# Context stage of an attention and mixture kernel: the product with the logarithm rows laid over all 128 rows of the array

## The chip, the cores and the metric

One core of one Trainium2 chip runs the whole program. The metric is device time of one execution in microseconds (us); lower is better. TensorE (PE in the rows) multiplies, VectorE is DVE, ScalarE is ACT, GpSimd is POOL, and SyncE (SP, its queue SPq) issues most transfers.

## What is computed

Images are pooled to tokens, joined with text tokens (64 sequences of 228 tokens, width 192), put through an attention layer with 12 heads of 16 columns and 8-bit rounding at every step, and then through a mixture of 16 experts. Only the attention matters here:

```python
q, k, v = fake_quant(to_heads(q)), fake_quant(to_heads(k)), fake_quant(to_heads(v))
scores = jnp.einsum('bhqd,bhkd->bhqk', q, k) / jnp.sqrt(jnp.float32(Dh))
scores = fake_quant(scores)
attn = fake_quant(jax.nn.softmax(scores, -1))
ctx = jnp.einsum('bhqk,bhkd->bhqd', attn, v)
```

## The kernel before

The program is a row of stages, each a block of its own in which the engines run their own instruction streams and meet by semaphores: tokenize, score range, row sum, context, mixer out, route, shared, expert. Nothing of one stage overlaps the next.

**The context stage** (`context_phase`) works on 32 pairs of sequences. For each pair the 12 heads of the two sequences make 8 groups of 3 heads, so there are 256 groups. SBUF rows are cut in four strips of 32: head `(c, j)` has its 16 rows of q and k in strip j, third c. A PSUM buffer of three banks holds a group, one bank a head, 456 columns (two halves of 228), 114 rows high. There are two such buffers.

`scores` builds a group's rounded logits in its PSUM banks by accumulation:

- L1019: 3 products with `step`, 2 rows high (a constant row and the first row of `aux`, the row maxima), 456 columns. The large constant pushes the sum to where float32 rounds to whole numbers.
- L1023: 6 products of k and q, 32 rows high, 228 columns.
- L1026: 3 products with `unround`, 1 row high, 456 columns, which take the large constant off again.
- L1028: 3 products with `terms`, 5 rows high, 456 columns, which add the rows 2 to 4 of the head's strip in `aux`: the logarithm of the row sum in three bf16 parts. `terms` is 0 for the first two rows and 1 for these three.

The three heads of a group always have different j, so their products lie in different strips of the array.

ScalarE then takes the exponential of a whole group (L1073, `cx_a`, int16), VectorE casts it (L1106, `cx_ab`), and `apply` multiplies it with v three groups later: 6 products, 114 rows high, each with 32 output columns (L1043). TensorE's order is: scores of group g+2, apply of group g-3, and so on. The scores of a group wait for the exponential two groups back (`exped`).

**The loads of a pair** are issued by SP in `load`: q, k, four transfers of `aux` rows, v. SP's order is load(i, 1), store(i, 0), load(i+1, 0), store(i, 1), and a `store` waits until VectorE has copied all six chunks of a finished pair out of PSUM (`copy_chunk`, L1092). So the load of the next pair stands behind the store of the last one.

**The constants** are set by VectorE ahead of the loop in `head_constants` (which the row sum stage calls too) and in the block's own first lines; SP waits for them (`constants`) before it issues the first load.

Of the kernel before, what the change touches and what calls it, by code (L numbers as in the profile page):

```python
# [6 lines left out]
BF16 = mybir.dt.bfloat16  # L7
# [14 lines left out]
SEQ = NPATCH + NTXT  # L22
NTOK = BATCH * SEQ
HALF = SEQ // 2
# [16 lines left out]
def sliding(i, s, g, groups):  # L41

    return (i, s, g) if g < groups else (i + s, 1 - s, g - groups)


def turns(engine, pairs, step):


    step(0, 0, True, False)
    with engine.Fori(0, pairs // 2 - 1) as i:  # L50
        step(i, 1, False, False)
        step(i + 1, 0, False, False)
    step(pairs // 2 - 1, 1, False, True)
# [29 lines left out]
def quant_scalars(v, scal, raw_max, unit, scale, factor):  # L83


    def col(k):
        return scal[:, k:k + 1]
    v.drain()
    v.tensor_scalar(col(TMP0), raw_max, 1.0 if unit is None else col(unit), TINY, ALU.mult, ALU.max)
    v.drain()  # L90
    v.tensor_scalar(col(scale), col(TMP0), 1.0 / QMAX, None, ALU.mult)
    v.drain()
    v.reciprocal(col(TMP1), col(scale))
    v.drain()
    v.tensor_scalar(col(factor), col(TMP1), 1.0 if unit is None else col(unit), None, ALU.mult)
    v.drain()
# [598 lines left out]
def head_constants(v, step, unround, aux):  # L695


    v.memset(step[:], 1.0)
    v.memset(unround[:], -4096.0)
    for s in range(2):  # L700
        v.memset(aux[s][:], 12288.0)
    v.drain()
    for j in range(4):
        ins = v.memset(step[32 * j:32 * j + 1], 4096.0)
    return ins

# [224 lines left out]
def context_phase(kit, q16_d, kb_d, vb_d, aux_d, ctx_d):  # L931
# [5 lines left out]
    with ExitStack() as ctx:  # L937
# [3 lines left out]
        aux = [kit.sb(ctx, f"cx_aux{s}", [128, 3, PAIR], BF16) for s in range(2)]  # L941
        step = kit.sb(ctx, "cx_step", [128, SEQ], BF16)
        unround = kit.sb(ctx, "cx_unround", [128, SEQ], BF16)
        terms = kit.sb(ctx, "cx_terms", [128, SEQ], BF16)
        a16 = [kit.sb(ctx, f"cx_a16{b}", [HALF, 3, PAIR], I16) for b in range(4)]
        ab = [kit.sb(ctx, f"cx_ab{b}", [HALF, 3, PAIR], BF16) for b in range(4)]
        cx = [kit.sb(ctx, f"cx_out{s}", [128, 3, 2, SEQ], F32) for s in range(2)]
# [58 lines left out]
        @block.tensor  # L1006
        def _(pe):
            def scores(i, s, g):
                n = 2 * i + s
                if g == 0:  # L1010
                    pe.wait_ge(qk_in[s], 96 * i + 96)
                m = g // 4
                pe.wait_ge(exped, GROUPS * n + g + 1)
                heads = [divmod(3 * (g % 4) + b, 4) for b in range(3)]
                q = slice(m * SEQ, m * SEQ + SEQ)
                both = [s_ps[g % 2][:, b, 0:PAIR] for b in range(3)]
                row = [aux[s][32 * j:32 * j + 5, c, q][:, None, :].to_broadcast([5, 2, SEQ]) for c, j in heads]
                for b, (c, j) in enumerate(heads):
                    pe.matmul(both[b], step[32 * j:32 * j + 2, 0:HALF], row[b][0:2], start=True, stop=False)  # L1019
                for half in range(2):  # L1020
                    a = m * SEQ + half * HALF
                    for b, (c, j) in enumerate(heads):
                        pe.matmul(both[b][:, half * SEQ:half * SEQ + SEQ], kb[s][32 * j:32 * j + 32, c, a:a + HALF],  # L1023
                                  q16[s][32 * j:32 * j + 32, c, q], start=False, stop=False)
                for b, (c, j) in enumerate(heads):
                    pe.matmul(both[b], unround[32 * j:32 * j + 1, 0:HALF], row[b][0:1], start=False, stop=False)  # L1026
                for b, (c, j) in enumerate(heads):
                    mm = pe.matmul(both[b], terms[32 * j:32 * j + 5, 0:HALF], row[b], start=False, stop=True)  # L1028
                mm.then_inc(s_ready, 1)

            def apply(i, s, g):
                n = 2 * i + s
                m = g // 4
                if g == 0:
                    pe.wait_ge(v_in[s], 16 * i + 16)
                pe.wait_ge(cast, GROUPS * n + g + 1 + 4)
                for b in range(3):
                    head = 3 * (g % 4) + b
                    c, j = divmod(head, 4)
                    if j == 0:  # L1040
                        pe.wait_ge(c_copied, 6 * n + 3 * m + c + 1)
                    for half in range(2):
                        mm = pe.matmul(c_ps[(3 * m + c) % 2][32 * j:32 * j + 32, 0:SEQ], vb[s][:, 2 * m + half, head],  # L1043
                                       ab[g % 4][:, b, half * SEQ:half * SEQ + SEQ], start=(half == 0), stop=(half == 1))
                mm.then_inc(applied, 1)

            def step_pair(i, s, first, last):
                for g in range(GROUPS):
                    if not (last and g + 2 >= GROUPS):
                        scores(*sliding(i, s, g + 2, GROUPS))  # L1050
                    if g >= LAG:
                        apply(i, s, g - LAG)
                    elif not first:
                        apply(i - 1 + s, 1 - s, g - LAG + GROUPS)

            pe.sem_inc(applied, PAIRG)
            pe.sem_inc(s_ready, PAIRG)
            scores(0, 0, 0)
            scores(0, 0, 1)
            turns(pe, NPAIR, step_pair)  # L1060
            for g in range(GROUPS - LAG, GROUPS):
                apply(NPAIR // 2 - 1, 1, g)
# [13 lines left out]
        @block.vector  # L1076
        def _(v):
            head_constants(v, step, unround, aux)
            v.memset(terms[:], 1.0)
            v.drain()  # L1080
            for j in range(4):
                ins = v.memset(terms[32 * j:32 * j + 2], 0.0)
            ins.then_inc(constants, 1)
            nc.vector.memset(cmax1[:], 0.0)
            v.sem_inc(cast, 4)
            v.sem_inc(c_copied, 2)
            v.sem_inc(measured, 2)

            def copy_chunk(n, s, chunk):
                m, c = divmod(chunk, 3)  # L1090
                v.wait_ge(applied, GROUPS * n + 4 * m + c + 2 + PAIRG)
                v.tensor_copy(cx[s][:, c, m], c_ps[chunk % 2][:, 0:SEQ]).then_inc(c_copied, 1)  # L1092

            def measure(i, s):
                n = 2 * i + s
                v.wait_ge(c_copied, 6 * n + 6 + 2)
                v.tensor_reduce(cmax[:].rearrange("p (i s) -> p s i", s=2)[:, s, bass.ds(i, 1)], cx[s][:], AX.XYZ, ALU.max,
                                apply_absolute_value=True).then_inc(measured, 1)

            def step_pair(i, s, first, last):  # L1100
                n = 2 * i + s
                for g in range(GROUPS):
                    k = GROUPS * n + g
                    v.wait_ge(exped, k + 1 + 2)
                    v.wait_ge(applied, k - 4 + 1 + PAIRG)
                    v.tensor_copy(ab[g % 4][:], a16[g % 4][:]).then_inc(cast, 1)  # L1106
                    if g < 3 and not first:
                        copy_chunk(n - 1, 1 - s, 3 + g)
                    if g == 3 and not first:
                        measure(*((i, 0) if s else (i - 1, 1)))  # L1110
                    if g == 4:
                        v.wait_ge(cx_out[s], 16 * i + 16)
                    if 4 <= g < 7:
                        copy_chunk(n, s, g - 4)

            turns(v, NPAIR, step_pair)
            for chunk in range(3, 6):
                copy_chunk(NPAIR - 1, 1, chunk)
            measure(NPAIR // 2 - 1, 1)
            v.drain()  # L1120
            v.tensor_reduce(cmax1[:], cmax[:], AX.X, ALU.max).then_inc(cmax_ready, 1)
            v.wait_ge(cmaxg_ready, 1)
            quant_scalars(v, kit.scal, cmaxg[:], U_CTX, S_CTX, C_CTX)
# [1100 lines left out]
def build(nc, A, O):  # L2224

    with ExitStack() as ctx:
# [31 lines left out]
        row_sum_phase(kit, qb_d, kb_d, q16_d, aux_d)  # L2258
        kit.clear_semaphores()
        context_phase(kit, q16_d, kb_d, vb_d, aux_d, ctx_d)  # L2260
        kit.clear_semaphores()
        mixer_out_phase(kit, ctx_d, xt_d, h_d, A["gate_wt"], x2_d, x2t_d, lt_d, O)
# [39 lines left out]
```

## Time and profile before

| what | value |
|---|---|
| median of 3 runs | 5807.23 us (5791.16 to 5816.0) |
| the profiled execution | 5807.1 us, span 5805.3 us |
| TensorE clock granted, mean over the span | 0.718 of full speed |

The profile is of one execution. Times of its rows count from the start of the span. A granted clock of 0.50 is the lower of the engine's two levels (1.2 GHz), 1.00 the upper (2.4 GHz). The context stage runs from about 2283 to 2890 us.

### The profile page before, as it was taken

Reading aid. Unit: us, or ns where it says so; the run is one execution under the profiler, and the core shown is the slowest. Engines: PE = TensorE matmul, PEld = TensorE weight load, DVE = VectorE, ACT = ScalarE, POOL = GpSimd, SP = SyncE. Lnnn points to the kernel's source line nnn. Section 1 sums busy time; section 2 is a strip of 40 time slices with the busy share of each in tenths; the row PEclk is TensorE's granted clock in tenths of the full one; section 3 lists DMA queues with packets and bytes.
Section 4 is the critical chain, followed back from the end, with each engine's and each line's share of the span. In section 5 each row is a group of like instructions: output and inputs, shape, how many; then the busy total and the mean of one; then the engine's idle time right before and its main releaser. Section 6 shows DMA issues by size and latency. Waiting matters only on the chain. (4 is left out here: it accounts for less than half of the span.)

```text
span 5805.3 us, 78444 instructions
## 1 busy us (share of the span) xinstructions
PE 3818.4 (66%) x25875; PEld 2750.9 (47%) x25875; DVE 3618.3 (62%) x4921; ACT 1641.9 (28%) x1966; POOL 1098.9 (19%) x748
## 2 busy tenths in 40 slices
PE   1554456111113774999841742899889999999998
PEld 0332233000002552444310321677689998889898
DVE  4665665899997995333368766777744444444433
ACT  0221212211112994666574210111111111111111
POOL 0000000111112440000000000000045555555554
PEclk8766667555555555555565555999899999999999
DMA  8777774644441331222253540222222323232321
GB/s 240 214 227 219 204 217 142 148 120 120 119 105 47 92 91 37 99 99 99 99 174 87 177 109 1 60 65 63 62 54 43 56 44 56 43 56 43 55 43 26
DMA packets 406115, 588.20 MB, mean 101 GB/s; under 512 B 111484, under 2 KB 336040, under 8 KB 393448
## 3 DMA queue, kind: packets, MB, share of 16 engines
q1 hardware_dynamic: 252008, 481.49, 29.5%
q0 software_dynamic: 102400, 47.31, 5.7%
q10 hardware_dynamic: 51584, 57.61, 3.4%
q8 instruction: 94, 1.54, 0.1%
q14 instruction: 29, 0.24, 0.0%
HBM read 391.92 MB, written 193.78 MB: 101 GB/s over the span
## 5 line engine op out<-in xcount | busy, mean ns | idle before, releaser
L2205 DVE TENSOR_TENSOR ex_h<-ex_u_ps,ex_g 128x456 f32<-128x456 f32 x384 | 242.9, 632 | 602.2 <-ACT ex_g L2166 602.2
L2166 ACT ACTIVATE ex_g<-ex_g_ps 128x456 f32<-128x456 f32 x384 | 211.7, 551 | 1273.9 <-PE ex_u_ps L1769 1273.9
L2079 POOL DMA_INDIRECT out_dram<-ex_o,idx x256 | 471.5, 1842 | 461.7 <-DVE ex_o L2214 403.2
L610 PE MATMUL s_ps<-kb,qb 16*114 16x228 bf16 x1536 | 121.6, 413 | 655.1 <-DVE absmax L630 626.5
L2144 PE MATMUL ex_o_ps<-we_d,ex_h 128*114 128x192 f32 x3072 | 515.5, 328 | 35.0 <-DVE ex_h L2205 35.0
L2144 PEld LDWEIGHTS ex_o_ps<-we_d,ex_h 128*114 128x114 f32 x3072 | 495.9, 178 | 49.8 <-DVE ex_h L2205 44.0
L349 PE MATMUL qv_ps<-xt,w_in_f 96*96 96x456 f32 x512 | 287.4, 726 | 258.7 <-ACT qk L434 229.9
L1073 ACT ACTIVATE cx_a<-cx_s_ps,scalars 114x1368 int16<-114x1368 f32 x256 | 357.1, 1401 | 188.8 <-PE cx_s_ps L1028 187.7
L629 DVE TENSOR_REDUCE rowmax<-s_ps 114x1824 f32 x192 | 393.0, 2047 | 15.1 <-PE s_ps L610 15.1
L610 PEld LDWEIGHTS s_ps<-kb,qb 16*114 16x114 bf16 x1536 | 52.4, 190 | 724.2 <-DVE absmax L630 695.3
L630 DVE TENSOR_REDUCE absmax<-s_ps 114x1824 f32 x192 | 393.0, 2047 | 0.0
L236 DVE TENSOR_REDUCE pooled<-patch_in 112x12 f32<-112x3072 f32 x112 | 371.1, 3344 | 30.3 <-DMA patch_in<-in_patches_dram 30.3
L861 DVE TENSOR_REDUCE rowsum<-rs_e 114x1824 f32 x192 | 376.3, 2041 | 12.7 <-ACT rs_e L844 12.7
L2071 POOL DMA_INDIRECT ex_xg<-x_rows,idx x256 | 321.3, 1255 | 289.0 <-issue 277.3
L844 ACT ACTIVATE rs_e<-rs_s_ps,scalars 114x1824 f32<-114x1824 f32 x192 | 334.9, 1783 | 28.4 <-DVE rowsum L861 16.8
L349 PEld LDWEIGHTS qv_ps<-xt,w_in_f 96*96 96x96 f32 x512 | 105.8, 216 | 421.3 <-ACT qk L434 242.2
L1767 PE MATMUL ex_g_ps<-ex_xt_hi,we_g_lo 96*128 96x456 f32 x768 | 292.7, 381 | 12.0 <-DVE ex_xt_hi L1761 6.6
L1768 PE MATMUL ex_g_ps<-ex_xt_lo,we_g_hi 96*128 96x456 f32 x768 | 285.0, 371 | 0.0
L1768 PE MATMUL ex_u_ps<-ex_xt_lo,we_u_hi 96*128 96x456 f32 x768 | 284.8, 371 | 0.0
L1767 PE MATMUL ex_u_ps<-ex_xt_hi,we_u_lo 96*128 96x456 f32 x768 | 284.0, 370 | 0.0
L1769 PE MATMUL ex_g_ps<-ex_xt_hi,we_g_hi 96*128 96x456 f32 x768 | 283.3, 369 | 0.0
L1769 PE MATMUL ex_u_ps<-ex_xt_hi,we_u_hi 96*128 96x456 f32 x768 | 283.2, 369 | 0.0
(299 smaller groups left out, 7656.5 us busy)
## 6 DMA issues: line engine op xcount, KB each, us to landing
patch_in<-in_patches_dram SPq DMA_DIRECT2D x112, 1344.0 KB, 10.9
qk_columns<-qk ACTq DMA_DIRECT2D x32, 684.0 KB, 4.2
qf<-qk_columns SPq DMA_DIRECT2D x256, 85.5 KB, 3.6
kf<-qk_columns SPq DMA_DIRECT2D x256, 85.5 KB, 3.7
context_t<-cx_out SPq DMA_DIRECT2D x32, 684.0 KB, 3.4
mo_c<-context_t SPq DMA_DIRECT2D x32, 684.0 KB, 4.0
h_tokens<-h ACTq DMA_DIRECT2D x32, 342.0 KB
x_columns<-xt ACTq DMA_DIRECT2D x32, 342.0 KB, 22.0
```

What stands on the lines that cost most here:

```text
L236: v.tensor_reduce(pooled[odd][:, t], xin[:, t].rearrange("p (c x) -> p c x", c=CHAN), AX.X, ALU.add)\
L349: mm = pe.matmul(qv_ps[0:KP, m % 2, 0:PAIR], w_in[0:KP, c, m * KP:m * KP + KP], xt[s][:, c], start=(c == 0), stop=(c == KC - 1))
L629: v.tensor_reduce(out[0], src, AX.X, ALU.max)
L630: v.tensor_reduce(out[1], src, AX.X, ALU.max, apply_absolute_value=True).then_inc(s_used, 1)
L844: act.activation(e32[g % 3][:], s_ps[g % 2][:, :, 0:PAIR], ACT.Exp, scale=kit.scal[0:HALF, S4:S4 + 1]).then_inc(exped, 1)
L861: v.tensor_reduce(out[:, bass.ds(i, 1)], e32[g % 3][:].rearrange("p j (h k) -> p j h k", h=2), AX.X, ALU.add).then_inc(summed, 1)
L1073: act.activation(a16[g % 4][:], s_ps[g % 2][:, :, 0:PAIR], ACT.Exp, scale=kit.scal[0:HALF, S4:S4 + 1]).then_inc(exped, 1)
L1767: pe.matmul(out, w_lo, x_hi, start=first, stop=False)
L1768: pe.matmul(out, w_hi, x_lo, start=False, stop=False)
L1769: return pe.matmul(out, w_hi, x_hi, start=False, stop=last)
L2079: nc.gpsimd.indirect_dma_start(out=out_d, out_offset=bass.IndirectOffsetOnAxis(ap=idx[x][:, q * CH + j:q * CH + j + 1], axis=0), in_=o[k % ...
L2144: mm = pe.matmul(o_ps[:, j // 2, j % 2 * D:j % 2 * D + D], h[s][:, f, j * HALF:j * HALF + HALF], wd[x][:, f], start=(f == 0), stop=(f == F ...
```

## The change

The last of the four products of `scores` is written over the whole height of the array. `terms` becomes a tile of four variants, one for each strip: variant j has ones in rows 32j+2 to 32j+4 and zeros everywhere else. The moving operand is the whole of `aux` (128 rows) in place of the head's 5 rows. So that rows which no transfer writes hold nothing that could harm, `aux` is cleared to 0, and the constant 12288 is written only in row 32j of each strip. As `head_constants` is shared, the row sum stage sets its constants in the same way.

```diff
     for s in range(2):
-        v.memset(aux[s][:], 12288.0)
+        v.memset(aux[s][:], 0.0)
     v.drain()
     for j in range(4):
+        for s in range(2):
+            v.memset(aux[s][32 * j:32 * j + 1], 12288.0)
         ins = v.memset(step[32 * j:32 * j + 1], 4096.0)
...
-        terms = kit.sb(ctx, "cx_terms", [128, SEQ], BF16)
+        terms = kit.sb(ctx, "cx_terms", [128, 4, HALF], BF16)
...
+                every = [aux[s][:, c, q][:, None, :].to_broadcast([128, 2, SEQ]) for c, j in heads]
...
                 for b, (c, j) in enumerate(heads):
-                    mm = pe.matmul(both[b], terms[32 * j:32 * j + 5, 0:HALF], row[b], start=False, stop=True)
+                    mm = pe.matmul(both[b], terms[:, j], every[b], start=False, stop=True)
                 mm.then_inc(s_ready, 1)
...
-            v.memset(terms[:], 1.0)
+            v.memset(terms[:], 0.0)
             v.drain()
             for j in range(4):
-                ins = v.memset(terms[32 * j:32 * j + 2], 0.0)
+                v.memset(terms[32 * j:32 * j + 5, j], 1.0)
+            v.drain()
+            for j in range(4):
+                ins = v.memset(terms[32 * j:32 * j + 2, j], 0.0)
             ins.then_inc(constants, 1)
```

On TensorE the number and the order of the instructions stay as they are, and the output of each product keeps its form; only the height of the operands of L1028 (now L1031) changes. VectorE's stream changes ahead of the loop. In the context stage it was, with the number of operations of a kind behind the x:

```order
L698 MEMSET cx_step 128x228
L699 MEMSET cx_unround 128x228
L701 MEMSET cx_aux 128x1368 x2
L704 MEMSET cx_step 1x228 x4
L1079 MEMSET cx_terms 128x228
L1082 MEMSET cx_terms 2x114 x4
L1084 MEMSET cmax 128x1
```

and is now, in the same place:

```order
L701 MEMSET cx_aux 128x684 x2
L705 MEMSET cx_aux 1x1368 x2
L706 MEMSET cx_step 1x228
L705 MEMSET cx_aux 1x1368 x2
L706 MEMSET cx_step 1x228
L705 MEMSET cx_aux 1x1368 x2
L706 MEMSET cx_step 1x228
L705 MEMSET cx_aux 1x1368 x2
L706 MEMSET cx_step 1x228
L1082 MEMSET cx_terms 128x228
L1085 MEMSET cx_terms 5x114 x4
L1088 MEMSET cx_terms 2x57 x4
```

Eight writes of one row of 1368 elements and four of `terms` came in; the clearing of `aux` is written as words of twice the size, so it has 684 elements in place of 1368. The same eight writes came in ahead of the row sum stage's loop.

## Rows read from the trace of the kernel before

**Rows 1.** Page: busy time, and granted clock in 40 slices of the span.
```profile
PE 3818.4 (66%) x25875; PEld 2750.9 (47%) x25875; DVE 3618.3 (62%) x4921; ACT 1641.9 (28%) x1966; POOL 1098.9 (19%) x748
...
PEclk8766667555555555555565555999899999999999
```
**Rows 2.** Stretches: length, busy us and count of PE, PEld, DVE, ACT, POOL, clock, DMA.
```profile
1830.00:2230.00 400.00, 267.51 (x4608) 198.20 (x4608) 386.27 (x200) 356.66 (x209) 180.61 (x96) 0.50 0.29 85
2300.00:2400.00 100.00, 96.93 (x924) 44.85 (x920) 38.93 (x81) 65.04 (x47) 0.00 (x0) 0.50 0.25 85
2400.00:2500.00 100.00, 95.41 (x906) 43.48 (x903) 39.04 (x81) 63.70 (x47) 0.00 (x0) 0.50 0.28 96
```
**Rows 3.** Page, costliest groups: the context stage's exponential.
```profile
L1073 ACT ACTIVATE cx_a<-cx_s_ps,scalars 114x1368 int16<-114x1368 f32 x256 | 357.1, 1401 | 188.8 <-PE cx_s_ps L1028 187.7
```
**Rows 4.** Timeline of PE, one group and its neighbours: start us, us, line, operation.
```profile
2406.81 0.63 PE L1019 MATMUL cx_s_ps<-cx_aux,cx_step 2*114 2x456 bf16 x3
2407.23 0.59 PE L1023 MATMUL cx_s_ps<-cx_q,cx_kb 32*114 32x228 f16 x6
2407.61 0.59 PE L1026 MATMUL cx_s_ps<-cx_aux,cx_unround 1*114 1x456 bf16 x3
2407.99 0.59 PE L1028 MATMUL cx_s_ps<-cx_aux,cx_terms 5*114 5x456 bf16 x3
2408.51 0.57 PE L1043 MATMUL cx_c_ps<-cx_ab,cx_vb 114*32 114x228 bf16 x6
2409.01 0.63 PE L1019 MATMUL cx_s_ps<-cx_aux,cx_step 2*114 2x456 bf16 x3
```
**Rows 5.** Timeline of PE in the mixer stage: products of 128 rows and 456 columns.
```profile
2948.52 2.51 PE L1252 MATMUL y_ps<-mo_cb,w_out 128*96 128x456 bf16 x6 [0.32 <-DVE mo_cb L1223]
...
2899.47 4.68 PE L1252 MATMUL y_ps<-mo_cb,w_out 128*96 128x456 bf16 x12 [12.11 <-DVE mo_cb L1223]
2905.28 1.35 PE L1252 MATMUL y_ps<-mo_cb,w_out 128*96 128x456 bf16 x6 [1.13 <-DVE mo_cb L1223]
```
**Rows 6.** Timeline at a border between pairs: PE, DVE and SP's queue.
```profile
2420.61 0.63 PE L1019 MATMUL cx_s_ps<-cx_aux,cx_step 2*114 2x456 bf16 x3 [0.49 <-DMA cx_aux<-row_terms]
...
2438.97 0.63 PE L1019 MATMUL cx_s_ps<-cx_aux,cx_step 2*114 2x456 bf16 x3 [0.65 <-DMA cx_aux<-row_terms]
...
2431.77 0.40 DVE L1092 COPY cx_out<-cx_c_ps 128x228 f32<-128x228 f32 x1 [1.39 <-PE cx_c_ps L1043]
...
2432.49 0.37 SPq L989 DMA_DIRECT2D context_t<-cx_out  x1
2433.24 0.36 SPq L977 DMA_DIRECT2D cx_q<-q_scaled  x1
```
**Rows 7.** Waits in the context stage: who, for whom, us in total, times, longest.
```profile
PE cx_s_ps L1019 <- DMA cx_aux<-row_terms: 66.3, 30, 45.4
```
**Rows 8.** Timeline at the start and the end of the context stage.
```profile
2283.88 1.20 DVE L701 MEMSET cx_aux<- 128x1368 bf16 x1 [0.23 <-issue]
2285.31 1.20 DVE L701 MEMSET cx_aux<- 128x1368 bf16 x1 [0.24 <-issue]
2286.66 1.25 DVE L704 MEMSET cx_step<- 1x228 bf16 x4
2287.99 0.25 DVE L1079 MEMSET cx_terms<- 128x228 bf16 x1
2288.37 0.80 DVE L1082 MEMSET cx_terms<- 2x114 uint32 x4
...
2289.28 0.37 SPq L977 DMA_DIRECT2D cx_q<-q_scaled  x1
...
2293.70 0.63 PE L1019 MATMUL cx_s_ps<-cx_aux,cx_step 2*114 2x456 bf16 x3 [45.39 <-DMA cx_aux<-row_terms]
...
2888.11 1.58 DVE L1097 TENSOR_REDUCE cmax<-cx_out 128x1 f32<-128x1368 f32 x1
```
**Rows 9.** Stretches of the mixer and the tokenize stage, same columns as the second group.
```profile
2904.00:2910.00 6.00, 2.85 (x13) 1.31 (x12) 3.30 (x5) 4.64 (x5) 0.00 (x0) 1.00 0.78 265
2911.00:2920.00 9.00, 8.11 (x20) 3.57 (x21) 4.85 (x6) 6.71 (x7) 0.00 (x0) 0.50 0.76 238
...
402.00:408.00 6.00, 0.00 (x0) 0.00 (x0) 5.57 (x14) 1.88 (x4) 0.00 (x0) 0.50 0.33 91
```
**Rows 10.** Timeline of PE in the tokenize stage, the last products ahead of that stretch.
```profile
396.96 2.86 PE L359 MATMUL qv_ps<-w_in_f,xt 96*114 96x192 f32 x16
399.75 1.55 PE L330 MATMUL h_ps<-chan_weights,pooled_t 12*114 12x192 f32 x8
```

## The prediction

> **What bounds the kernel now.** I read the page first for what the program as a whole looks like: TensorE is busy 66% of the span, VectorE 62%, and in the slices that hold the row sum and the context stage the granted clock is 5 tenths, the lower level of 1.2 GHz [rows 1]. Stages don't overlap, so the share of the whole says nothing of the context stage. The view by stretches does: from 2300 to 2500 us TensorE is busy 95 to 97 of each 100 us, VectorE 39, ScalarE 64 to 65, DMA a quarter [rows 2]. TensorE is the bound there, at the low clock. ScalarE is next: 256 exponentials of 1.40 us [rows 3].
>
> Then the timeline of one group [rows 4]. From L1019 at 2406.81 to the next L1019 at 2409.01 a group takes 2.20 us: 0.42 for the `step` products, 0.38 for the scores, 0.38 for `unround`, 0.52 for `terms`, 0.50 for `apply`. Three products of 456 columns take 0.38 us together here. That is what one alone takes: in the mixer stage six products 128 rows high with the same 456 columns take 2.51 us, of which the last ends some 0.6 after its start, so they follow each other at (2.51 - 0.61) / 5 = 0.38 us [rows 5]. So the three heads' low products now run side by side in their strips, for the price of one.
>
> Last, the border between pairs [rows 6]. A pair takes 2438.97 - 2420.61 = 18.36 us where 8 groups would take 17.64; the rest is a wait for the next pair's `aux` rows, 0.49 and 0.65 us at the two borders shown. In all the wait view has 66.3 us in 30 waits, of which 45.4 is the first, ahead of the stage [rows 7]. 32 pairs of 18.36 are 587.5 us; the stage takes 2888.11 - 2293.70 = 594.4 us [rows 8], so 7 us are its two ends.
>
> **The change, part by part.** The sum is made against the profiled execution, 5807.1 us, which stands 0.1 us under the median of 5807.2.
>
> *The product itself.* An operand 128 rows high covers all four strips, so nothing can run beside it: three products one after the other cost 3 x 0.38 = 1.14 us in place of 0.38, plus 0.76 a group [rows 4, 5]. Over 256 groups that is 194.6 us, all of it on the path, as TensorE is the bound and ScalarE (1.40 us) is already waiting in a group of 2.20.
>
> *The changes of form.* Where TensorE goes from strips to products 114 rows high, L1028 to L1043, the step is 0.52 and not 0.38; from there back to strips it is 0.50, where two products of 228 columns in a row are 0.38 [rows 4]. Each change of form costs 0.12 to 0.14 us, and between the three strip forms it costs 0 to 0.04. After the change a group has three such borders, not two: strips to full height, full height to `apply`, which differs now in its output columns alone, and `apply` to strips. No row shows a border of the middle kind. At worst it costs what the others do, 0.13 us, 33 us in all; it may cost nothing; and below nothing is open too, since the weights of `apply` might now be loaded ahead, but then the border that it replaces is the one already paid, so nothing is gained beyond the 0. The new first border has a bound below as well: if full height is entered as cheaply as strips follow strips, 33 us come off again. I take 0.13 for all three, as every border that is shown between unlike forms has that price. The period becomes 2.205 + 0.76 + 0.13 = 3.095 us, that is 0.89 x 256 = +227.8 us.
>
> The Trainium skill bears on this border: "TensorEngine Tiling (Array Packing)", section Key Properties, says that changing the tiling mode, not only the tile, drains the engine. The 0.52 against 0.38 agrees. By that rule the middle border drains too and the sum stays; without it the sum would be 33 us lower.
>
> *The wait at the border of pairs.* The load of a pair is issued behind the store of the pair before. From the first scores of a pair (2420.61) to the end of its chunk copies (2431.77 + 0.40 = 2432.17) is 11.56 us, 5.24 groups; from there through SP's queue and the transfers to the next pair's first product (2438.97) is 6.8 us, which TensorE does not set [rows 6]. With a period of 3.095 the loop through the load takes 5.24 x 3.095 + 6.8 = 23.0 us and 8 groups take 24.8. The wait is hidden, with 1.8 us to spare. That gives back 0.72 us at some 30 borders, -21.6 us. If the cover is missing, that term is 0.
>
> *The constants.* SP issues the first load only after VectorE has set them, so all of it is on the path: L1082 ends at 2289.17, and the load goes out at 2289.28 [rows 8]. Eight writes of one row of 1368 elements are added. A `step` write of one row costs the same 0.31 from start to start (1.25 for four) per 228 elements, and the full tile of `aux` costs 1.20 us, so I take 1.20 for a row and 0.06 to 0.23 between: 10.1 to 11.4 us. Clearing `aux` in words twice as wide halves two writes, -1.2. In the context stage the new `terms` writes and their drain add about 1.0. The same eight writes are made in the row sum stage, whose load waits in the same way. Together 2 x 9.6 + 1.0 = 20 us, between 18 and 22.
>
> *The clock.* This decides the sign. If the engine stays at 0.50, the sum is 5807.1 + 227.8 - 21.6 + 20 = 6033 us. Nothing of the row sum stage's loop or of the stages behind is touched.
>
> **What the rows say of the clock.** Being busy is not enough: the context stage has 95 to 97% and is granted 0.50; row sum, with products of up to 32 rows in all four strips, has 67% and is granted 0.50 [rows 2]. Height matters. In the mixer stage products of 128 rows bring the engine up to 1.00 after twelve of them in a row in 4.68 us [rows 5], or a stretch that is busy 8.11 of 9.0 us [rows 9], and it then stays at 1.00 through idle gaps of 1.13 us. In the tokenize stage TensorE is busy without a gap until 401.3 us, half of the last time with products 12 rows high [rows 10], and by 402 it is at 0.50 [rows 9]. The changed loop has full height for 1.14 us and 114 rows for 0.38 in 3.095, 49% of its time; now it is 0.38 of 2.20, 17%. The stretches ahead of the rises have 90% and more. Zeros in the operands speak neither way: half the rows of the mixer's weights are zero as well (each strip holds 16 rows of a head), and it does rise. So I expect 0.50 throughout, but 49% lies between what stays down and what goes up, and the products of 1 to 32 rows may count for more than their height.
>
> **The rivals.**
>
> *The clock rises (faster).* Everything on TensorE halves, as 0.38 becomes 0.19 in the mixer (1.35 for six, their last one's end included [rows 5]). The period is 3.095 / 2 = 1.55 us, still above ScalarE's 1.40 [rows 3]. But then the load is late: 5.24 x 1.55 + 6.8 = 14.9 us a pair against 12.4 for the groups. 32 x 14.9 + 7 = 484 us for the stage in place of 594.4, and with the constants 5807.1 - 110 + 20 = 5717 us. It decides as soon as the engine comes up and holds through that wait of 2.5 us at each border. For it: busy share near 100%, a tripled time at full height. Against it: the 49% above. If it falls at each border and rises again, the time lies between 5780 and 5960. The Trainium skill has a rule for it, in "TensorE: Matmul & The Clock Gate", section Part 1: the low clock is the default and activity of the engine releases it. Read as busy share alone it would give this rival's 5717, but by that reading the stage would be up already, and the trace has 0.50 at 95%.
>
> *Full height products overlap after all, or the border is hidden.* Then a group stays at 2.20 and only the constants are paid: 5807.1 + 20 = 5827 us. Against it, the 0.38 between the mixer's products [rows 5].
>
> *The borders cost more.* If entering full height also exposes a weight load on each of the three products (some 0.13 each, by the price of a border), two more such steps are 2 x 33 = 66 us: about 6085 us with the wait still hidden.
>
> **How the numbers follow.** Low clock with the prices above: 0.82, between 5807.1 + 194.6 - 33 - 21.6 + 18 = 5965 and 6085 us. Clock up for most of the stage: 0.12, about 5717. Up and down: 0.04, 5780 to 5960. Overlap: 0.02, 5827. The likeliest gives 6033 us; the range 5960 to 6085 holds nearly all of its 0.82, thus 8 in 10, and leaves the rest out. A measurement of this kernel tells about 0.5% from no change, 29 us: faster by more than that 0.14, within it 0.03, slower 0.83.
>
> **What would show it.** In the profile after: the three `terms` products start 0.38 us apart and not 4 ns; the period is 2.96 to 3.10 us; clock 0.50 in all stretches of the stage; the wait of L1019's successor for `aux` is gone but for the first; ScalarE's idle time rises by some 0.9 us a group; the stage grows from 594 to about 800 us; and the first loads of both stages go out some 10 us later. A clock of 1.00 in the stage makes the forecast wrong in sign, and then the waits for `aux` at the borders must have grown to some 2.5 us each.

## The result, and the profile after

| what | before | after |
|---|---|---|
| median | 5802.3 us (4 runs) | 6049.85 us (4 runs, 6045.21 to 6054.02) |
| ratio | 1 | 1.0418, 95% interval 1.0395 to 1.0442 |
| profiled execution | 5807.1 us, span 5805.3 | 6053.1 us, span 6051.3 |
| granted clock, mean | 0.718 | 0.714 |

The change makes the kernel 4.2% slower. The forecast was 6033 us, the sum for the profiled execution; it took 6053. Of all executions reported here one lies far outside the spread of its kernel, 8194.5 us, one of ten of the kernel before with loads ahead of stores; its cause is not known, and it is left out of that ratio.

The page after, its busy and clock rows, answers to [rows 1], and its row of the changed product says how often and how long:

```profile
PE 4057.9 (67%) x25875; PEld 2828.1 (47%) x25875; DVE 3637.9 (60%) x4941; ACT 1642.3 (27%) x1966; POOL 1098.7 (18%) x748
...
PEclk9676667555555555555555555699989999999999
...
L1076 ACT ACTIVATE cx_a<-cx_s_ps,scalars 114x1368 int16<-114x1368 f32 x256 | 358.5, 1400 | 396.6 <-PE cx_s_ps L1031 396.4
...
L1031 PE MATMUL cx_s_ps<-cx_aux,cx_terms 128*114 128x456 bf16 x768 | 355.6, 599 | 0.0
```

ScalarE works as long as before, but waits 396.6 us for TensorE where it waited 188.8 [rows 3]. The stretch view of the stage after (columns as in [rows 2]) shows an engine that is never idle and is granted the lower level throughout:

```profile
2330.00:3110.00 780.00, 780.00 (x5208) 324.11 (x5202) 228.62 (x463) 367.15 (x264) 0.00 (x0) 0.50 0.20 69
```

The timeline of TensorE for one group after, against [rows 4]:

```profile
2504.72 0.63 PE L1022 MATMUL cx_s_ps<-cx_aux,cx_step 2*114 2x456 bf16 x3
2505.14 0.59 PE L1026 MATMUL cx_s_ps<-cx_q,cx_kb 32*114 32x228 f16 x6
2505.52 0.59 PE L1029 MATMUL cx_s_ps<-cx_aux,cx_unround 1*114 1x456 bf16 x3
2506.04 1.39 PE L1031 MATMUL cx_s_ps<-cx_aux,cx_terms 128*114 128x456 bf16 x3
2507.36 0.58 PE L1046 MATMUL cx_c_ps<-cx_ab,cx_vb 114*32 114x228 bf16 x6
2507.86 0.63 PE L1022 MATMUL cx_s_ps<-cx_aux,cx_step 2*114 2x456 bf16 x3
```

A group takes 3.14 to 3.15 us (eight of them 25.2) in place of 2.20. The `terms` products take 1.32 and not 0.52, `unround` before them 0.52 and not 0.38. The border to `apply` is still paid: 1.39 less the last product's 0.585 is 0.81 from the first to the third start, and `apply` begins 0.51 after that, 0.13 more than a product takes. The three starts are not even either. This row of the stage's first group shows two of the three:

```profile
2319.49 1.01 PE L1031 MATMUL cx_s_ps<-cx_aux,cx_terms 128*114 128x456 bf16 x2
```

1.01 less 0.585 is 0.43 between first and second, which leaves 0.38 to the third.

The waits for `aux` at the borders of pairs [rows 7] are gone but for the first one, ahead of the stage:

```profile
PE cx_s_ps L1022 <- DMA cx_aux<-row_terms: 55.5, 1, 55.5
```

And the constants. The first row is that of the kernel before and belongs to [rows 8]; the others are from after:

```profile
2283.15 0.25 DVE L698 MEMSET cx_step<- 128x228 bf16 x1 [34.55 <-PEq L75]
```
```profile
2296.78 0.25 DVE L698 MEMSET cx_step<- 128x228 bf16 x1 [33.79 <-PEq L75]
...
2297.37 1.35 DVE L701 MEMSET cx_aux<- 128x684 uint32 x2
2299.10 1.20 DVE L705 MEMSET cx_aux<- 1x1368 bf16 x1 [0.38 <-issue]
...
2313.61 0.37 SPq L979 DMA_DIRECT2D cx_q<-q_scaled  x1
...
2318.17 0.63 PE L1022 MATMUL cx_s_ps<-cx_aux,cx_step 2*114 2x456 bf16 x3 [55.47 <-DMA cx_aux<-row_terms]
```

From the first memset to the first load it is 16.8 us now and was 6.1, +10.7; in the row sum stage 14.9 against 4.9, +10.0 (first memset and first load, before and after):

```profile
1828.47 0.25 DVE L698 MEMSET rs_step<- 128x228 bf16 x1
...
1833.34 0.37 SPq L759 DMA_DIRECT2D rs_qb<-q_whole  x1
```
```profile
1832.92 0.25 DVE L698 MEMSET rs_step<- 128x228 bf16 x1
...
1847.82 0.37 SPq L761 DMA_DIRECT2D rs_qb<-q_whole  x1
```

The loop, from the first product to the last `cmax`, went from 594.4 to 807.0 us (3125.16 - 2318.17), +212.6. Together that is 233 of the 246 us between the two profiled executions. The remaining 13 lie in stages that the change doesn't touch (4 ahead of row sum, 9 behind the context stage); 13 us are 0.2%, less than single runs of one kernel differ by.

### The profile page after: what moved, and what is told of

Its sections match the earlier page's. It is cut to its first block and busy times, and to the rows that moved or that the text cites. A ratio compares the mean times of both kernels' runs of the same rounds, so it can differ in the third digit from the quotient of the medians.

```text
span 6051.3 us, 78465 instructions
## 1 busy us (share of the span) xinstructions
PE 4057.9 (67%) x25875; PEld 2828.1 (47%) x25875; DVE 3637.9 (60%) x4941; ACT 1642.3 (27%) x1966; POOL 1098.7 (18%) x748
## 5 line engine op out<-in xcount | busy, mean ns | idle before, releaser
L1076 ACT ACTIVATE cx_a<-cx_s_ps,scalars 114x1368 int16<-114x1368 f32 x256 | 358.5, 1400 | 396.6 <-PE cx_s_ps L1031 396.4
L236 DVE TENSOR_REDUCE pooled<-patch_in 112x12 f32<-112x3072 f32 x112 | 371.1, 3343 | 25.2 <-DMA patch_in<-in_patches_dram 25.2
L1031 PE MATMUL cx_s_ps<-cx_aux,cx_terms 128*114 128x456 bf16 x768 | 355.6, 599 | 0.0
L1098 DVE COPY cx_out<-cx_c_ps 128x228 f32<-128x228 f32 x192 | 75.9, 396 | 457.4 <-PE cx_c_ps L1046 457.4
L846 ACT ACTIVATE rs_e<-rs_s_ps,scalars 114x1824 f32<-114x1824 f32 x192 | 334.7, 1782 | 33.6 <-DVE rowsum L863 16.8
```

The lines of the kernel that those rows point to most:

```text
L236: v.tensor_reduce(pooled[odd][:, t], xin[:, t].rearrange("p (c x) -> p c x", c=CHAN), AX.X, ALU.add)\
L1031: mm = pe.matmul(both[b], terms[:, j], every[b], start=False, stop=True)
L1076: act.activation(a16[g % 4][:], s_ps[g % 2][:, :, 0:PAIR], ACT.Exp, scale=kit.scal[0:HALF, S4:S4 + 1]).then_inc(exped, 1)
```

## The experiments

Two questions were open. The small one: are the terms of the sum what they were taken for. The large one: what keeps the clock at 0.50 in a stage whose TensorE never rests, since at 1.00 the same change would have paid. My theory was that the height of the products counts and that the loop after the change lies between what comes up and what stays down. The rival: being busy counts, and something else in the stage keeps it down.

### The terms of the sum

**Loads ahead of stores, on the kernel before.**

```diff
             load(0, 0)
+            load(0, 1)
             with sp.Fori(0, NPAIR // 2 - 1) as i:
-                load(i, 1)
-                store(i, 0)
                 load(i + 1, 0)
+                store(i, 0)
+                load(i + 1, 1)
                 store(i, 1)
-            load(NPAIR // 2 - 1, 1)
```

> The kernel before, with the loads of a pair issued ahead of the store of the pair two back (SP's order alone). My theory: the wait for the aux rows at each border of pairs comes from that store, so it is gone, a pair takes 8 x 2.205 = 17.64 us in place of 18.36, and 30 borders give back 21.6 us: about 5781 us against 5802, ratio 0.996. Rival: the wait is the transfers' own time, then nothing changes (ratio 1.000) and the wait view still has some 21 us of short waits.

Measured: ratio 0.9958 (0.9943 to 0.9972), median 5782.1 us. The wait view has only the first wait left:

```profile
PE cx_s_ps L1019 <- DMA cx_aux<-row_terms: 43.8, 1, 43.8
```

So the wait came from the store in front of the load, and was worth 24 us (16 to 33 by the interval) where 21.6 were worked out.

**The same edit on the changed kernel.**

> The changed kernel with the same edit of SP's order. My theory: with a period of 3.15 us the wait is hidden already, so nothing changes: about 6050 us, ratio to before 1.042. Rival: a part of the wait is still inside the 3.15 us, then it falls by up to 20 us, ratio 1.039.

Measured: ratio 1.042 (1.0395 to 1.0446), against 1.0418 for the change alone. To within the intervals, some 15 us, nothing was left to give back, and the wait view of the change alone has no such wait: the change had hidden it, as the term said.

**The constants as before, on the changed kernel.**

```diff
-        v.memset(aux[s][:], 0.0)
+        v.memset(aux[s][:], 12288.0)
...
-        for s in range(2):
-            v.memset(aux[s][32 * j:32 * j + 1], 12288.0)
```

> The changed kernel with aux set as a whole to 12288, as before the change, and without the eight writes of one row; the products are untouched, as terms has zeros against those rows. My theory: the constants cost 10.0 us in each of the two stages, all on the path, so about 6030 us, ratio 1.038. Rival: they are partly hidden, then between 1.038 and 1.042. SP's first load goes out some 6 us after the first memset in both stages and not 15 to 17.

Measured: ratio 1.0363 (1.0339 to 1.0388), 0.0055 under the change, 32 us; the two intervals allow 4 to 60. The rows are sharper:

```profile
2287.80 0.25 DVE L698 MEMSET cx_step<- 128x228 bf16 x1 [33.58 <-PEq L75]
...
2294.59 0.37 SPq L977 DMA_DIRECT2D cx_q<-q_scaled  x1
```

6.8 us to the first load, 10.0 less than the change has; 4.9 in the row sum stage, also 10.0 less. So 20 us of the slowdown were never needed by the change: the other rows of `aux` may hold 12288, as `terms` is zero there.

### What the clock follows

**A burst of tall products ahead of the loop.** 24 products of 128 rows and 456 columns on constants, issued once, while the first load is on its way; their result is overwritten.

```diff
+            pe.wait_ge(constants, 1)
+            for _ in range(24):
+                pe.matmul(s_ps[1][:, 2, 0:PAIR], unround[:, 0:HALF], step[:, None, :].to_broadcast([128, 2, SEQ]),
+                          start=True, stop=True)
```

> The changed kernel with 24 products of 128 rows and 456 columns on constants at the start of the context stage, while the first load is on its way; their result is overwritten. Theory: these bring the clock to 1.00, and the loop, which has tall products for half its time, holds it there until the first wait for aux at a border (some 2.4 us long at that speed); then it is at 0.50 again and doesn't come back. So 1.00 for one or a few pairs, each of which saves about 10 us, against some 5 us for the burst: 6020 to 6050 us, ratio 1.037 to 1.043. Rival A: the loop can't hold the clock at all, 6055 us. Rival B: the loop also brings it back up after a wait, then about 5720 us, ratio 0.986.

Measured: ratio 1.0405 (1.0371 to 1.0439). In stretches:

```profile
2314.00:2340.00 26.00, 24.46 (x274) 11.95 (x275) 8.90 (x19) 19.60 (x15) 0.00 (x0) 1.00 0.14 47
2350.00:2450.00 100.00, 100.00 (x672) 41.51 (x670) 29.73 (x60) 46.72 (x35) 0.00 (x0) 0.50 0.21 72
```

The loop is at 1.00 from its start and at 0.50 from about 2347 us on. What lies between is this row:

```profile
2345.88 0.40 PE L1022 MATMUL cx_s_ps<-cx_aux,cx_step 2*114 2x456 bf16 x3 [2.39 <-DMA cx_aux<-row_terms]
```

a wait of 2.39 us for the next pair's rows. The forecast's rival "the clock rises" had put that wait at 2.5 us and the loop does run into it. Behind it the clock doesn't come back by itself: from 2350 to 3100 us it is 0.50.

**The burst with loads ahead of stores**, so that this wait is gone.

> The changed kernel with the burst of 24 tall products ahead of the loop and with SP's loads ahead of the stores, so that no wait stands at the borders. Theory: the clock is brought to 1.00 and the loop holds it to the stage's end. The period is 3.147 / 2 = 1.57 us, above ScalarE's 1.40; 256 x 1.57 + 7 = 410 us for the loop in place of about 806: 5650 to 5670 us, ratio 0.975. Rival: the loop can't hold the clock, about 6055 us, ratio 1.043.

Measured: ratio 1.0378 (1.0352 to 1.0404). Neither forecast held. The clock stayed at 1.00 for longer, 64.9 us, and then fell all the same:

```profile
2312.00:2370.00 58.00, 55.69 (x644) 27.19 (x643) 25.41 (x52) 45.58 (x33) 0.00 (x0) 1.00 0.35 112
2380.00:2480.00 100.00, 100.00 (x672) 41.43 (x671) 29.73 (x60) 47.37 (x34) 0.00 (x0) 0.50 0.22 72
```

The timeline around the fall, which comes at 2375.4, shows a table load on ScalarE and TensorE standing for it:

```profile
2372.27 1.28 ACT L1080 ACT_TABLE_LOAD   x1 [0.34 <-PE cx_s_ps L1031]
2373.57 2.69 ACT L1080 ACTIVATE cx_a<-cx_s_ps,scalars 114x1368 int16<-114x1368 f32 x2
...
2375.02 0.40 PE L1022 MATMUL cx_s_ps<-cx_aux,cx_step 2*114 2x456 bf16 x3 [0.78 <-ACT cx_a L1080]
```

ScalarE's loop loads its table anew in each of 16 passes. At 0.50 that hides in ScalarE's slack; at 1.00 TensorE stands for 0.78 us. It is no clean proof: the loads of the two passes before let it stand for 1.41 and for 0.78 us, and the clock stayed up through both:

```profile
2317.94 0.40 PE L1022 MATMUL cx_s_ps<-cx_aux,cx_step 2*114 2x456 bf16 x3 [1.41 <-ACT cx_a L1080]
...
2346.11 0.40 PE L1022 MATMUL cx_s_ps<-cx_aux,cx_step 2*114 2x456 bf16 x3 [0.78 <-ACT cx_a L1080]
```

Nor is 64.9 us the rule. The profiled execution, 5999.9 us, is the shortest of four; the others took 22 to 44 us more. An estimate: a pass of 16 groups takes 50.4 us at 0.50 (16 x 3.147) and 28.9 at 1.00 (2346.11 to 2375.02), so this is what losing the clock one or two passes earlier would cost.

The same kernel with the constants set as before the change did the same, 64.9 us at 1.00 and a fall beside the third wait for a table load:

> As the burst with early loads on the changed kernel, and the constants of aux set as before the change. Theory: both gains add up, some 20 us less than that kernel: about 5635 us, ratio 0.971. Rival: the burst needs the later start and the clock falls before the loop begins, about 6035 us, ratio 1.040.

Measured: ratio 1.0354 (1.0325 to 1.0383), median 6011.9 us. The forecast of 5635 us rested on a clock held to the end, and missed with it; the constants' 20 us are within the two intervals. Here too the profiled execution, 5980.8 us, is the shortest, by 28 us.

**ScalarE's loop written out**, on top of that last kernel; its table is then loaded once.

```diff
-            with act.Fori(0, NPAIR // 2) as i:
+            for i in range(NPAIR // 2):
```

> The changed kernel with the burst, SP's loads ahead of the stores, the constants of aux as before the change, and ScalarE's loop of the context stage written out, so that its table is loaded once and not sixteen times. In the run with burst and early loads the clock stayed at 1.00 for 64.9 us and fell when a table load of 1.28 us let TensorE stand for 0.78. Theory: without it nothing lets the clock fall; the period is the 1.755 us seen there, 256 x 1.755 + 7 = 456 us for the loop in place of 594, so about 5675 us, ratio 0.977. Rival: the loop at 1.00 is marginal and falls anyway after some tens of us, then about 6000 us, ratio 1.035.

Measured: ratio 0.9764 (0.9719 to 0.9809), median 5670.5 us, faster than both kernels. The clock stays up for 454 us, from within the burst to the end of the loop:

```profile
2283.00:2733.00 450.00, 449.24 (x5372) 216.59 (x5370) 232.35 (x476) 358.52 (x256) 0.00 (x0) 1.00 0.38 124
```

and a group, from one L1020 to the next, takes 1.755 us:

```profile
2499.77 0.40 PE L1020 MATMUL cx_s_ps<-cx_aux,cx_step 2*114 2x456 bf16 x3
2500.01 0.36 PE L1024 MATMUL cx_s_ps<-cx_q,cx_kb 32*114 32x228 f16 x6
2500.21 0.36 PE L1027 MATMUL cx_s_ps<-cx_aux,cx_unround 1*114 1x456 bf16 x3
2500.50 0.79 PE L1029 MATMUL cx_s_ps<-cx_aux,cx_terms 128*114 128x456 bf16 x3
2501.21 0.38 PE L1044 MATMUL cx_c_ps<-cx_ab,cx_vb 114*32 114x228 bf16 x6
2501.53 0.40 PE L1020 MATMUL cx_s_ps<-cx_aux,cx_step 2*114 2x456 bf16 x3
```

The kernel with one line's difference has the ratio 1.0354, and all four executions of this one lie between 5652 and 5677 us. So it was ScalarE's hardware loop that let the clock fall. That it was its table load is read from the rows, which show no other time spent at the border of a pass: the exponential begins 0.02 us after the load ends. The tall products here are nearly all zeros, 3 rows of ones in 128; zeros in the weights did not let the clock fall.

**Height or busy time.** A first try, the burst and early loads on the kernel before:

> The kernel before with the same burst and the same order of loads, its last products still 5 rows high. Theory that height counts: the clock comes up in the burst and falls within the first groups, the rest of the stage is at 0.50 with a period of 2.205 us: about 5785 us. Rival, that a busy engine holds the clock once it has it: 1.00 to the end, the period is then ScalarE's 1.40 us or a little above, about 5590 us.

It took 5793.1 us, and was at 0.50 again by 2307. But that loop's start has a wait of 2.08 us for the first exponential, so it could be the wait or the low products: inconclusive. The burst was put into the middle of the first pair, where the pipeline is full, with early loads and ScalarE's loop written out. Both kernels were run once with it, and the two differ by the change alone.

```diff
+                for _ in range(lift):
+                    pe.matmul(both[2], unround[:, 0:HALF], step[:, None, :].to_broadcast([128, 2, SEQ]), start=True,
+                              stop=True)
...
-                        scores(*sliding(i, s, g + 2, GROUPS))
+                        scores(*sliding(i, s, g + 2, GROUPS), lift=24 if first and g == 3 else 0)
```

> The kernel before with early loads, ScalarE's loop written out, and 24 tall products in the middle of the first pair, after which nothing but the loop itself can lower the clock: the low products only, no wait for a load or a table. Theory that height counts: the clock comes up in the burst and is back at 0.50 within some 10 us; 5795 us. Rival that busy time counts: with ScalarE as the bound TensorE is still at work for some 80% of each group at 1.00, the clock stays up and the loop runs at about 1.45 us a group, 5620 us.

> The changed kernel with the very same three edits (early loads, ScalarE's loop written out, 24 tall products in the middle of the first pair). Theory: it stays at 1.00 to the end of the stage with 1.755 us a group, about 5700 us. Rival, that the place of the burst or the fill of the pipeline at the start made the difference: it falls as the kernel before does, about 6050 us.

Measured: 5782.0 us with the low products, 5711.1 with the tall ones. The low ones first: the groups follow each other at 1.24 us, and then

```profile
2310.00:2315.00 5.00, 5.00 (x65) 2.87 (x66) 0.83 (x3) 1.94 (x2) 0.00 (x0) 1.00 0.01 3
2320.00:2420.00 100.00, 100.00 (x955) 46.11 (x958) 42.25 (x86) 63.76 (x46) 0.00 (x0) 0.50 0.30 99
```

and the tall ones:

```profile
2310.00:2336.00 26.00, 12.43 (x74) 5.73 (x75) 9.07 (x22) 6.88 (x5) 0.00 (x0) 0.50 0.27 84
2342.00:2780.00 438.00, 438.00 (x5237) 211.26 (x5234) 226.77 (x465) 347.44 (x249) 0.00 (x0) 1.00 0.38 123
```

The low ones lose the clock at about 2316.4 us, 4.4 us after the burst's end at 2312.0, and TensorE stands for 0.08 us in between, where the low groups run ahead of ScalarE's 1.40 us. That is too little to be the cause: the tall products kept the clock through waits of 1.41 and 0.78 us above. With them TensorE has no idle time and keeps the clock for 438 us and more. So busy time alone does not decide; the height of the `terms` products is what differs.

**A low burst.** The burst ahead of the loop with operands 32 rows high, all in one strip, and a wait for its end behind it (0.07 us in the timeline), on the changed kernel with early loads, one execution:

> The changed kernel with early loads and a burst of 24 products of 456 columns that are 32 rows high, all in one strip, so that TensorE is as busy as in the tall burst with a quarter of the height. Theory that height counts: the clock stays at 0.50 in the burst and in the loop, about 6050 us. Rival: it comes up in the burst as with the tall ones, and the loop holds it for some 60 us, about 6025 us.

Measured: 6030.9 us. Fully busy for 8 us, and not raised:

```profile
2292.00:2300.00 8.00, 8.00 (x22) 4.46 (x21) 0.00 (x0) 0.00 (x0) 0.00 (x0) 0.50 0.75 215
```

The time by itself tells nothing: it is nearer to the rival's 6025 than to the theory's 6050, and the kernel without a burst took 6032 to 6050 in four executions. The clock row decides. The tall bursts, of as many products, took 6.4 to 7.3 us and ended at 1.00 each time; the low one took 9.4 us and was at 0.50 to its end.

**Two tall products in the group, no burst.** `unround` over the whole height as well (a `lift` tile like `terms`), with early loads:

```diff
-                    pe.matmul(both[b], unround[32 * j:32 * j + 1, 0:HALF], row[b][0:1], start=False, stop=False)
+                    pe.matmul(both[b], lift[:, j], every[b], start=False, stop=False)
```

> The changed kernel with early loads, and the unround products over the whole height too (zeros outside the head's own row). No burst. Theory: tall products now fill (2.28 + 0.38) of about 3.91 us, 68% of the loop against 48%, and the other products count by their height; I expect that this brings the clock to 1.00 by itself. The period is then 3.91 / 2 = 1.95 us, 256 x 1.95 + 7 = 506 us in place of 594: with 21 us of constants about 5740 us, ratio 0.989. Rival: the clock stays at 0.50, 256 x 3.91 = 1001 us, about 6240 us, ratio 1.075.

Measured: ratio 0.9982 (0.9963 to 1.0), median 5799.1 us. The clock came up by itself in the first groups and stayed:

```profile
2325.00:2870.00 545.00, 539.10 (x5283) 287.56 (x5280) 229.06 (x469) 370.64 (x268) 0.00 (x0) 1.00 0.30 100
```

The direction held, the size did not: a group takes 2.14 us and not 1.95 (starts of L1023 at 2601.41 and 2603.54 in its timeline), 49 us over the stage. So the loop with twice the tall work raised the clock without help, and what the clock gave, the second row of tall products took.

## Why the prediction was right, and where it was off

- **The product itself**, +0.76 us a group: right. Products over the whole height don't overlap. Their starts are 0.38 apart with one exception, the second, at 0.43. That 0.05 was not in the sum, and is the term that was mis-sized: over 256 groups 13 us, the period 3.15 for 3.095, and so above the 2.96 to 3.10 that the prediction named as its sign.
- **The three borders of form** at 0.13 to 0.14 each: right, the unseen middle one (full height to `apply`) included. The range had allowed it to be free. The Trainium skill, "TensorEngine Tiling (Array Packing)", section Key Properties, states that a change of the tiling mode drains the engine. The trace agrees at a border where the output columns alone change: 0.51 where a product takes 0.38.
- **The wait at the border of pairs**: right, shown from both sides, ratio 0.9958 without it before the change, and no difference after.
- **The constants**, 20 us: 20.7 in the rows, and 10.0 a stage in the run without them.
- **The clock**: right that it stays at 0.50. The reason given, height and not busy share, stood on the mixer's rows and is now shown by the burst in two kernels that differ by the change only. The tokenize rows [rows 9, 10] carry less than was put on them: the clock there was 1.00 through the low products and fell only behind the last, at about 401.6 us, with TensorE idle since 401.3. The step that missed something is the weight of the rival "the clock rises": I judged the loop as if it either came up or did not. The runs showed two cases: the changed loop did not raise the clock in 807 us, but held it once it was up, to the end of the stage where no wait for a load or a table was left in it.
- **The rival's price**, 5717 us, was in part right: at 1.00 the load was late by 2.39 us where 2.5 was worked out. But the period there is 1.755 us and not half of 3.1, and the table load wasn't seen at all. Nor did the clock hold through that wait.
- **The range's upper end**, 6085 us, doesn't follow from its rival's terms: 6033 + 66 is 6099. The measured time lies below both.

The sum was 6033 and the execution took 6053. Of the 20 us between them 13 lie in stages that were not touched and 0.7 in the constants. The loop grew by 212.6 us for a forecast of 206.2: 13 more for the period, and some 7 less because the stage's two ends, put at 7 us as before, came out at about 1 (32 pairs of 25.18 are 805.8 of the 807.0); why is open.

## What to carry to other kernels

Padding a product to the whole array was paid three times here (no more side-by-side strips, one more border of form, constants), and the time came back only where the clock came up; so ask separately whether the loop raises the clock and whether it holds it, and look for what interrupts it. For this loop, which could hold but not raise it, some 7 us of tall products in a gap that is idle anyway were enough, once its waits were taken away: late loads, and a table load in each pass of a hardware loop. The fastest version here, at 0.9764, has the slower kernel's products.

## What the runs showed of the hardware that I had not expected

- Raising and holding the clock are different: the same products in the same order stayed at 0.50 for 807 us when they started there, and at 1.00 to the end of the loop, 451 us, when they started there.
- A short standstill may be enough at 1.00, and its length does not tell. Of three waits behind a table load, of 1.41, 0.78 and 0.78 us, the first two were survived and the third came with the fall, in the profiled executions of both kernels that had them. What sets the third apart is open. The mixer has idle gaps of 1.13 us without a fall [rows 5]; its products are all tall. With two tall products a group the waits are 0.39 us, and the clock stayed up through all of them.
- Borders of form don't halve with the clock. At 1.00 `apply` takes 0.32 us where its two products in a row take 0.19, and `unround` to `terms` 0.29 for 0.19: 0.10 to 0.13 a border, against 0.13 to 0.14 at 0.50. That is most of why the period is 1.755 and not 1.57, and 2.14 and not 1.95.
- A memset of one row costs as much as one of 128 (1.20 us for 1368 elements), and one with zero is written in words of twice the size and takes half.

Left open, and not tried: whether products of 32 rows in all four strips at once count as tall ones do, and what the second product's 0.05 us is.
